# The keys' products of a recurrent stage made one pair of steps ahead, with a ring of eight states in place of twelve

## The chip, the cores and the metric

One Trainium2 chip, one of its cores. The metric is the device time of one execution of the program in microseconds; every time below is for this one core. Engines: PE is TensorE (matrix products), PEld its weight loads, DVE VectorE, ACT ScalarE, POOL GpSimd, SP SyncE.

## What is computed

Four layers in a row on a batch of B = 4 rows of L = 512 positions with C = 512 channels: cross attention, two layers of a recurrent kind (time mixing and channel mixing), and a latent attention with an MLP. Only the two recurrent layers touch the change. For every head (32 heads of 16 channels) a state of 16 x 16 runs over the positions:

```python
def step(s, inp):
    k_l, v_l, w_l, r_l = inp
    a = k_l[..., :, None] * v_l[..., None, :]
    out = jnp.einsum('bhs,bhst->bht', r_l, faaaa * a + s)
    s_new = a + w_l[..., None] * s
    return (s_new, out)
_, outs = jax.lax.scan(step, s0, seq)          # then a norm per head, a gate, and Wo
...
x = x + y * g @ Wo.T
xc = _ln(x, ln2_w, ln2_b)                      # channel mixing
...
x = x + rr * (kk @ fWv.T)
```

k, v, w, r and the gate come from matrix products of five mixes of the normed input with its neighbour of the position before.

## The kernel before

The program is four stages one after the other: layer0, the stage rwkv for both recurrent layers, layer3. The change is in rwkv. It works through 8 items (2 layers times 4 batch rows), each of 64 steps, so 512 steps T. One step is one of the 16 value channels j of one of four groups g of 8 heads (128 partitions are the 8 heads times 16 key channels), over all 512 positions at once: VectorE's scan instruction (L1156) computes the state of that channel for all positions, state = decay * state + k*v, and writes it with its start value into slot T % SLOTS of the ring S. What surrounds a step:

- spread(pair), L978, on TensorE: four small products copy the values of two steps over the partitions, into PSUM banks 0 and 1 or 2 and 3 (pair % 2). It waits for VectorE's product of pair - 2, which read the same banks.
- recur(T), L1139, on VectorE: at even T one product for both steps (L1150) of that spread with the keys, into the one tile kvb of two rows; it waits for the scan T-1 to end, since that scan reads kvb. The first scan waits for the product. At T % 4 == 0 the scan also waits until TensorE has read the slots that it overwrites.
- recur(T), L1434, on GpSimd: the state times the receptance (L1441), in place in S.
- first(a), L1295, on ScalarE: start values of four slots; read(a), L992, on TensorE: reads the states of four steps into PSUM bank 4, summed over the key channels.
- group steps, L1003 and others: after the 16 steps of a group, the norm per head and the gate. TAKE_Y takes bank 4, COEF and ADD_Y add the term of faaaa, CENTRE, VAR and RSTD give the norm, TURN_R and SPREAD_R spread it, SCALE_Y and GATE_Y apply it. Each is in turn a few instructions on TensorE, ScalarE, VectorE and GpSimd.

All else of the neighbouring items (front: norm, mixes, four gemms of item + 1; back: W_O, norm, channel mixing of item - 1) is woven between the steps by a planner that runs when the program is built. Order.beside makes one list of events. Within step T stand, in this order: spread of pair T//2 + 1 (even T), first (T % 4 == 0), recur, split, the group steps that are due, units of front and back by a budget, and last the read that is due: read(a) at T = 4a + READ_LAG. The group steps are due at fixed distances, GROUP_AT, from the read that ends the group (T = 16g + 12 + READ_LAG in an item). Every engine runs its own part of this one list, in its order. Matrix tiles other than spreads and reads take turns in three PSUM banks (5 to 7), and a tile waits for the one three before it to be taken out (ring_bank, L968).

In an item of the middle (1 to 6) the units stand so: the shift of the front at T = 1, its mixes xx (L1233) at 3 to 6, lora (L1083) at 9, mixes of decay, key and values (L1072 on TensorE, L1248 on VectorE) at 10 to 14, the gemms W_K, W_V, W_R, W_G and W_O (L1064, L1062) to T = 43, the turn of the back at 45 (L1038), the mixes of channel mixing (L1219) one each at 46 to 53, W_FK at 53 and 54, W_FR at 56 and 57, W_FV at 58 to 60, the norm of the front two items on at 60 and 61. The back of item 6 is alone in item 7: W_O at 23 to 25, W_FK at 40 and 42.

## Time and profile before

| what | value |
|---|---|
| median of 3 runs | 4415.56 us (4415.46 to 4417.91) |
| profiled execution | 4415.84 us, its span 4414.0 us |
| busy, whole span | PE 3817.7, PEld 1822.0, DVE 2834.7, ACT 1528.9, POOL 1730.1 us |
| mean granted clock of PE | 0.923 |
| first and last scan | 936.6 and 2807.7 us from the span's start |
| scan, L1156 | 512 of 1661 ns on average, 1251 to 2371 |
| product with the keys, L1150 | 256 of 1216 ns |
| GpSimd's product, L1441 | 512 of 1523 ns on average |

A row of a timeline gives the start and the duration of an instruction, or from the first start to the last end of several of one kind in a row (x3); in brackets the idle time of the engine before it and what ended it. A fp32 matrix product counts as two or more instructions. PEclk is the share of its full clock that TensorE was granted. For a busy time by stretch the count of instructions stands in brackets.

### The profile page before, as it was taken

What the parts mean: (1) busy time and instruction counts of PE and PEld (TensorE: products, weight loads), DVE (VectorE), ACT (ScalarE), POOL (GpSimd) and SP (SyncE); (2) the same over time, 40 slices, a digit from 0 to 9 for tenths busy, and PEclk for the clock granted to TensorE, in tenths of its full rate; (3) what the DMA queues carried; (4) which work ended last, traced back from release to release, by engine and by line L of the source; (5) the groups of instructions that cost most, each with busy time, mean ns of one, the idle gap of its engine ahead of it and who ended that gap; (6) DMA issues with size and microseconds to landing.
All of it is one profiled execution on the core that took longest, in us unless ns stands there. A gap on an engine that the chain in (4) does not pass through costs nothing. (4 is left out here: it accounts for less than half of the span.)

```text
span 4414.0 us, 45406 instructions
## 1 busy us (share of the span) xinstructions
PE 3817.7 (86%) x15488; PEld 1822.0 (41%) x15488; DVE 2834.7 (64%) x4140; ACT 1528.9 (35%) x3143; POOL 1730.1 (39%) x1471
## 2 busy tenths in 40 slices
PE   6989889778888979888788977689899999999988
PEld 3544445333333433333333432335444544544543
DVE  4776868559887778787887788517605812831760
ACT  5765858212222212222222211115413611731550
POOL 1020110258767667585767676422103202301310
PEclk9999999889898979889898977799999999999999
DMA  5041331211011110201111110143213113212311
GB/s 143 11 93 28 75 57 28 78 43 38 20 39 58 67 57 29 77 19 43 53 39 57 48 48 19 48 180 75 70 45 105 48 62 111 65 48 94 78 41 38
DMA packets 89494, 262.11 MB, mean 59 GB/s; under 512 B 14256, under 2 KB 37680, under 8 KB 72240
## 3 DMA queue, kind: packets, MB, share of 16 engines
q1 hardware_dynamic: 68816, 212.25, 15.1%
q0 software_dynamic: 18432, 37.77, 3.7%
q10 hardware_dynamic: 2016, 9.19, 0.6%
q8 instruction: 124, 2.03, 0.2%
q14 instruction: 106, 0.87, 0.1%
HBM read 209.36 MB, written 49.81 MB: 59 GB/s over the span
## 5 line engine op out<-in xcount | busy, mean ns | idle before, releaser
L1441 POOL TENSOR_TENSOR rw_S<-rw_S,rw_recept 128x512 f32<-128x512 f32 x512 | 774.2, 1523 | 440.5 <-DVE rw_S L1156 431.0
L1156 DVE TENSOR_TENSOR_SCAN rw_S<-rw_decay,rw_s,rw_kv 128x512 f32<-128x512 f32 x512 | 840.0, 1661 | 9.1
L1064 PE MATMUL psum<-rw_xf,rw_w 128*128 128x512 f32 x1280 | 591.4, 611 | 5.5 <-DVE rw_xf L1219 4.7
L988 PE MATMUL psum<-rw_value_parts,rw_pick 32*128 32x512 f32 x1024 | 214.3, 501 | 237.7 <-DVE rw_kv L1150 232.7
L480 ACT ACTIVATE l_p<-l_nz,l_nmax 128x512 f32<-128x512 f32 x512 | 365.8, 717 | 63.7 <-DVE l_nmax L423 62.3
L1951 ACT ACTIVATE l_p<-l_nz,l_nmax 128x1024 f32<-128x1024 f32 x256 | 294.5, 1150 | 261.1 <-DVE l_nmax L1867 251.4
L1064 PEld LDWEIGHTS psum<-rw_xf,rw_w 128*128 128x128 f32 x1280 | 241.6, 195 | 317.4 <-issue 309.0
L301 PE MATMUL psum<-ident,l_p 128*128 128x128 f32 x2048 | 324.2, 283 | 47.8 <-ACT l_pT L469 44.1
L1723 PE MATMUL psum<-ident,l_p 128*128 128x128 f32 x2048 | 318.0, 287 | 40.4 <-ACT l_wv L1941 15.6
L423 DVE CUSTOM_DVE_ANT_0 l_nz<-psum,l_mask 128x512 f32<-128x512 f32 x512 | 331.2, 683 | 11.9 <-PE psum L311 8.3
L301 PEld LDWEIGHTS psum<-ident,l_p 128*128 128x128 f32 x2048 | 243.9, 143 | 201.7 <-ACT l_pT L469 114.9
L1986 POOL TENSOR_TENSOR l_parts<-l_part,l_parts 128x512 fp32r<-128x512 f32 x48 | 60.8, 1268 | 670.4 <-ACT l_parts L1934 670.2
L1723 PEld LDWEIGHTS psum<-ident,l_p 128*128 128x128 f32 x2048 | 232.4, 143 | 213.0 <-DVE l_wv L1849 53.7
L1150 DVE TENSOR_TENSOR rw_kv<-psum,rw_key 128x1024 f32<-128x1024 f32 x256 | 311.4, 1216 | 6.4 <-DVE rw_S L1156 2.6
L1867 DVE CUSTOM_DVE_ANT_0 l_nz<-psum,l_mb 128x1024 f32<-128x1024 f32 x256 | 310.2, 1214 | 3.0 <-PE psum L1736 3.0
L1916 DVE TENSOR_TENSOR rows<-psum,rows 128x512 f32<-128x512 f32 x16 | 9.9, 682 | 420.7 <-PE psum L1805 420.7
L988 PEld LDWEIGHTS psum<-rw_value_parts,rw_pick 32*128 32x128 f32 x1024 | 86.7, 209 | 418.2 <-DVE rw_kv L1150 303.1
L1999 POOL DMA_DIRECT2D l_stack<-q_parts x192 | 96.6, 503 | 396.1 <-PE psum L1736 387.9
L311 PE MATMUL psum<-l_ks,l_qs 96*128 96x512 bf16 x512 | 203.5, 401 | 50.6 <-DMA l_qs<-q_parts 28.8
L1485 POOL TENSOR_TENSOR rw_xf<-rw_xf,rw_xa 128x512 f32<-128x512 f32 x160 | 231.3, 1471 | 39.3 <-DVE rw_xf L1248 39.3
L1797 PE MATMUL psum<-l_oT,l_m 128*128 128x512 f32 x512 | 222.6, 597 | 3.4 <-DVE l_oT L1909 3.4
L1805 PE MATMUL psum<-l_part,l_p 128*128 128x512 f32 x512 | 220.8, 593 | 3.1 <-ACT l_p L1977 3.1
(215 smaller groups left out, 6049.5 us busy)
## 6 DMA issues: line engine op xcount, KB each, us to landing
rw_w<-in_rw_w SPq DMA_DIRECT2D x64, 1024.0 KB, 4.8
l_stack<-k_parts POOLq DMA_DIRECT2D x192, 128.0 KB, 2.6
rows<-x_scratch SPq DMA_DIRECT2D x16, 1024.0 KB, 4.8
k_parts<-l_parts SPq DMA_DIRECT2D x32, 512.0 KB, 2.7
l_part<-in_l_m SPq DMA_DIRECT2D x32, 512.0 KB, 3.3
l_qs<-q_parts SPq DMA_DIRECT2D x96, 128.0 KB, 4.5
l_stack<-q_parts POOLq DMA_DIRECT2D x192, 64.0 KB, 2.4
x_scratch<-rows SPq DMA_DIRECT2D x9, 1024.0 KB, 5.5
```

The costliest lines, as they stand in the source:

```text
L301: mm = pe_.transpose(ps[:, lt * P:(lt + 1) * P], pr[:, N % (3 * LT), s * P:(s + 1) * P], ident[:, :])
L423: dve_.tensor_tensor_reduce(out=nz[:, N % 3, :], in0=bank[N % 3], in1=mask[:, n % LT, :], scale=-1.0, scalar=3.0e38, op0=ALU.add, op1=ALU. ...
L480: act_.activation(pr[:, N % (3 * LT), :], nz[:, N % 3, :], ACT.Exp, scale=-1.0, bias=nmax[:, n:n + 1], accum_out=den[:, n:n + 1]).then_inc ...
L988: mm = pe_.matmul(bank[pair % 2 * 2 + jj % 2], pick[rows, jj // 4, :], value_parts[rows, g % 2, part, :], start=part == 0, stop=part == 1)
L1064: mm = pe_.matmul(ps, weight[:, k, m * P:(m + 1) * P], x[:, k, :], start=k == 0, stop=k == CT - 1)
L1150: dve_.tensor_tensor(kvb[:, :, :], psum[:, pair % 2 * 2 * BANK:(pair % 2 + 1) * 2 * BANK].rearrange("p (a l) -> p a l", a=2), side["key"][ ...
L1156: dve_.tensor_tensor_scan(S[:, T % SLOTS, 1:L + 1], side["decay"][:, g, :], kvb[:, T % 2, :], s0[:, item % B, g, j:j + 1], ALU.mult, ALU.a ...
L1441: pool_.tensor_tensor(S[:, T % SLOTS, 0:L], S[:, T % SLOTS, 0:L], sides[item % 2]["recept"][:, g, :], ALU.mult).then_inc(sem["rS_ready"], 1)
L1485: pool_.tensor_tensor(x, x, xa[:, c, 1:L + 1], ALU.add).then_inc(sem["mixed"], 1)
L1723: mm = pe_.transpose(ps[:, lt * P:(lt + 1) * P], pr[:, (h * LT + lt) % (2 * LT), s * P:(s + 1) * P], ident[:, :])
L1867: dve_.tensor_tensor_reduce(out=nz[:, n % 2, :], in0=psum[:, (n % 2) * 2 * BANK:(n % 2 + 1) * 2 * BANK], in1=mb[:, :], scale=-1.0, scalar= ...
L1951: act_.activation(pr[:, n % (2 * LT), :], nz[:, n % 2, :], ACT.Exp, scale=-1.0, bias=nmax[:, n:n + 1], accum_out=den[:, n:n + 1]).then_inc ...
```

## The change

SLOTS goes from 12 to 8 and READ_LAG from 8 to 5: the ring holds eight states, and the event read(a) stands at T = 4a + 5 and no longer at 4a + 8, the group steps behind it likewise three steps earlier. The tile kvb becomes two tiles (pair % 2). The product of a pair with the keys is a function of its own, key_products; it runs at the odd step ahead of its pair, before that step's scan, and waits for the scan 2 * pair - 3 (the last reader of its tile) instead of the one just before it. The wait for the decays stands at the first step of a group, by itself. The first scan of a pair still waits for the pair's product.

```diff
--- before.py
+++ after.py
@@ -526,8 +526,8 @@
 
 ITEMS = NL * B
 NREC = CT * RS
-SLOTS = 12
-READ_LAG = 8
+SLOTS = 8
+READ_LAG = 5
 AHEAD, MOST = 3, 8.0
 COSTS = {"split": 0.0, "stats": 0.0, "rsqrt": 0.0, "scale": 0.0, "turn": 0.6, "ffn_mix": 0.0, "xx": 0.0, "lora": 3.4, "rank": 3.4, "decay": 0.9,
          "mix": 0.9, "gemm": 3.4}
@@ -829,7 +829,7 @@
         tmb = sb("rw_tmb", [P, L])
         dT = sb("rw_dT", [P, L])
         S = sb("rw_S", [P, SLOTS, L + 1])
-        kvb = sb("rw_kv", [P, 2, L])
+        kvb = sb("rw_kv", [P, 2, 2, L])
         ta = sb("rw_ta", [P, L])
         tb = sb("rw_tb", [P, L])
         hu = sb("rw_hu", [P, 2, P])
@@ -1136,24 +1136,31 @@
                     chain.settle()
                     dve_.tensor_tensor(xw[:, m, :], xw[:, m, :], gamma, ALU.mult).then_inc(sem["late_scaled"], 1)
 
+            def key_products(pair):
+                item, g, j = pair * 2 // NREC, pair * 2 // RS % CT, pair * 2 % RS
+                if j == 0:
+                    dve_.wait_ge(sem["ring_act"], counts("ring_act", "gemm", item, W_K, g))
+                if pair >= 2:
+                    dve_.wait_ge(sem["state_ready"], counts("state_ready", pair * 2 - 3))
+                dve_.wait_ge(sem["spread_mm"], counts("spread_mm", pair))
+                dve_.tensor_tensor(
+                    kvb[:, pair % 2, :, :], psum[:, pair % 2 * 2 * BANK:(pair % 2 + 1) * 2 * BANK].rearrange("p (a l) -> p a l", a=2),
+                    sides[item % 2]["key"][:, g, :].unsqueeze(1).broadcast_to([P, 2, L]), ALU.mult).then_inc(sem["kv_ready"], 1)
+
             def recur(T):
                 item, g, j = T // NREC, T // RS % CT, T % RS
-                side = sides[item % 2]
+                pair = T // 2
+                if T == 0:
+                    key_products(0)
+                if T % 2 == 1 and T + 1 < ITEMS * NREC:
+                    key_products(pair + 1)
+                if j == 0:
+                    dve_.wait_ge(sem["decay_ready"], counts("decay_ready", "decay", item, g))
                 if T % 2 == 0:
-                    pair = T // 2
-                    if j == 0:
-                        dve_.wait_ge(sem["ring_act"], counts("ring_act", "gemm", item, W_K, g))
-                        dve_.wait_ge(sem["decay_ready"], counts("decay_ready", "decay", item, g))
-                    if T:
-                        dve_.wait_ge(sem["state_ready"], counts("state_ready", T - 1))
-                    dve_.wait_ge(sem["spread_mm"], counts("spread_mm", pair))
-                    dve_.tensor_tensor(
-                        kvb[:, :, :], psum[:, pair % 2 * 2 * BANK:(pair % 2 + 1) * 2 * BANK].rearrange("p (a l) -> p a l", a=2),
-                        side["key"][:, g, :].unsqueeze(1).broadcast_to([P, 2, L]), ALU.mult).then_inc(sem["kv_ready"], 1)
                     dve_.wait_ge(sem["kv_ready"], counts("kv_ready", pair))
                 if T >= SLOTS and T % 4 == 0:
                     dve_.wait_ge(sem["read_mm"], counts("read_mm", (T - SLOTS) // 4))
-                dve_.tensor_tensor_scan(S[:, T % SLOTS, 1:L + 1], side["decay"][:, g, :], kvb[:, T % 2, :],
+                dve_.tensor_tensor_scan(S[:, T % SLOTS, 1:L + 1], sides[item % 2]["decay"][:, g, :], kvb[:, pair % 2, T % 2, :],
                                         s0[:, item % B, g, j:j + 1], ALU.mult, ALU.add).then_inc(sem["state_ready"], 1)
 
             def group(e):
```

## Rows read from the trace of the kernel before

**Rows 1.** Busy times by stretch, item 3: stretch, PE, PEld, DVE, ACT, POOL, clock, DMA, GB/s

```profile
1628.60:1877.50 248.90, 216.02 (x701) 89.39 (x701) 198.61 (x188) 54.48 (x106) 173.92 (x120) 0.90 0.13 47
```

**Rows 2.** Busy times by stretch, A, full stretch and B of item 3, same columns

```profile
1612.00:1660.00 48.00, 29.52 (x114) 12.15 (x114) 43.83 (x44) 8.91 (x18) 34.10 (x24) 0.68 0.18 66
...
1660.00:1795.00 135.00, 131.64 (x444) 53.99 (x444) 108.63 (x107) 35.45 (x67) 98.14 (x68) 1.00 0.11 39
...
1795.00:1826.00 31.00, 19.97 (x57) 8.65 (x53) 30.75 (x27) 4.03 (x11) 21.20 (x16) 0.67 0.00 1
```

**Rows 3.** Who waited for whom, recurrent stage: us in total, times, longest us

```profile
PE psum L988 <- DVE rw_kv L1150: 232.7, 61, 8.8
```

**Rows 4.** Timeline of PE in B of item 3: start, us, what, [idle before <-releaser]

```profile
1803.93 1.22 PE L988 MATMUL psum<-rw_value_parts,rw_pick 32*128 32x512 f32 x4 [8.68 <-DVE rw_kv L1150]
...
1809.88 1.22 PE L988 MATMUL psum<-rw_value_parts,rw_pick 32*128 32x512 f32 x4 [1.91 <-DVE rw_kv L1150]
...
1811.03 1.93 PE L999 MATMUL psum<-rw_S,rw_places 128*32 128x512 f32 x8
...
1812.89 12.55 PE L1064 MATMUL psum<-rw_xf,rw_w 128*128 128x512 f32 x24
...
1830.32 10.57 PE L1062 MATMUL psum<-rw_w,rw_xf 128*128 128x512 f32 x24
```

**Rows 5.** Timeline of PE, then POOL, middle of item 3's full stretch

```profile
1723.11 0.73 PE L988 MATMUL psum<-rw_value_parts,rw_pick 32*128 32x512 f32 x4
...
1718.15 4.46 POOL L1441 TENSOR_TENSOR rw_S<-rw_S,rw_recept 128x512 f32<-128x512 f32 x3
```

**Rows 6.** Timeline of PE, DVE and POOL in A of item 4

```profile
1864.28 1.06 PE L1018 MATMUL psum<-rw_headrow,rw_ta 128*128 128x8 f32 x8
...
1888.09 1.22 PE L988 MATMUL psum<-rw_value_parts,rw_pick 32*128 32x512 f32 x4 [4.13 <-DVE rw_kv L1150]
...
1899.54 2.05 PE L1009 MATMUL psum<-rw_ta,rw_hu 128*128 128x512 f32 x2 [0.33 <-issue]
...
1901.38 7.59 PE L1083 MATMUL psum<-rw_xf,rw_w 128*128 128x512 f32 x16
...
1873.09 0.33 DVE L1168 RECIPROCAL rw_rstd<-rw_rstd 128x32 f32<-128x32 f32 x1
...
1874.77 1.28 DVE L1156 TENSOR_TENSOR_SCAN rw_S<-rw_decay,rw_s,rw_kv 128x512 f32<-128x512 f32 x1
...
1899.91 2.11 DVE L1156 TENSOR_TENSOR_SCAN rw_S<-rw_decay,rw_s,rw_kv 128x512 f32<-128x512 f32 x1
...
1873.26 1.09 POOL L1441 TENSOR_TENSOR rw_S<-rw_S,rw_recept 128x512 f32<-128x512 f32 x1 [4.48 <-DVE rw_S L1156]
...
1888.76 5.63 POOL L1441 TENSOR_TENSOR rw_S<-rw_S,rw_recept 128x512 f32<-128x512 f32 x3
```

**Rows 7.** Timeline of DVE, then POOL, in B of item 3

```profile
1795.41 0.35 DVE L1168 RECIPROCAL rw_rstd<-rw_rstd 128x32 f32<-128x32 f32 x1
...
1798.49 1.57 DVE L1219 SCALAR_TENSOR_TENSOR rw_xf<-rw_sx,rw_vec,rw_xa 128x512 f32<-128x512 f32 x1
...
1807.97 0.72 DVE L1219 SCALAR_TENSOR_TENSOR rw_xf<-rw_sx,rw_vec,rw_xa 128x512 f32<-128x512 f32 x1
...
1795.49 4.03 POOL L1479 TENSOR_TENSOR rw_sx<-rw_xa 128x512 f32<-128x512 f32 x4
```

**Rows 8.** Timeline of PE behind A of item 3: the mixes of the values

```profile
1681.84 1.12 PE L1072 MATMUL psum<-rw_tm,rw_w 128*128 128x512 f32 x2 [2.68 <-DVE rw_xf L1248]
```

**Rows 9.** Timeline of DVE in item 7

```profile
2674.76 0.69 DVE L1260 TENSOR_TENSOR rows<-psum,rows 128x512 f32<-128x512 f32 x1 [3.21 <-PE psum L1062]
...
2748.25 0.69 DVE L1178 TENSOR_TENSOR rw_ta<-psum,rw_value 128x512 f32<-128x512 f32 x1 [5.79 <-PE psum L1009]
...
2748.86 1.21 DVE L1150 TENSOR_TENSOR rw_kv<-psum,rw_key 128x1024 f32<-128x1024 f32 x1
...
2750.11 2.52 DVE L1156 TENSOR_TENSOR_SCAN rw_S<-rw_decay,rw_s,rw_kv 128x512 f32<-128x512 f32 x2
```

## The prediction

> **What bounds the kernel now.** I read the table of times and of busy engines first, then the busy times by stretch, then who waited for whom, then the timelines of the stretches that this pointed at. The profiled execution took 4415.84 us, 0.28 us over the median of 4415.56, around a span of 4414.0 us. The change touches the recurrent stage alone: 512 steps in some 1872 us, 42% of the span. [rows 1] show that no engine bounds it: in the 64 steps of item 3 (248.9 us; items 1 to 6 are alike) TensorE is busy for 216 us and VectorE for 199, so each idles while the other works. Items 0 and 7 have half of the matrix products and take 194 us each.
>
> [rows 2] cut item 3 into its parts, and this is the view to learn from. In stretch A (48 us: the last norm, the token shift, its mixes) VectorE is busy 91% and TensorE 62%. Then come 135 us at 98% TensorE. In stretch B (31 us: the mixes of the channel block) VectorE is busy 99% and TensorE 64%. Then TensorE is full again until the next A. Time is won only by shortening VectorE's chain in A and B, by taking TensorE's work out of the two full stretches, or by letting one engine run further ahead of the other at a border. Items 0 and 7 are VectorE's nearly throughout.
>
> [rows 3] give the waits. TensorE waited 232.7 us, 61 times, for a product with the keys (L1150) before a spread. That is what the change attacks. But all of it lies in A, in B and in items 0 and 7, where VectorE is the slow one: TensorE's idle time there is mostly the shadow of VectorE's chain, and there are not 232.7 us to be won.
>
> **The change, part by part.** Below, T is the step in its item.
>
> (1) The product for pair p moves from T=2p to T=2p-1, ahead of that step's scan; none is added. A spread waits for the product of two pairs before, so TensorE may pass one step earlier: in B the spread at 1803.93 waited 8.68 us and the one at 1809.88 1.91 us [rows 4]. The new wait, product for spread at T=2p-1 with a scan queued behind it and GpSimd behind the scan, is covered where VectorE is slow, since a spread is emitted a step ahead and TensorE stands waiting at the next one. Where TensorE is full, VectorE would wait a few us, but there it idles anyway (50 us an item, 248.9 less 198.6 [rows 1]).
>
> (2) The read of four states moves from T=4a+8 to 4a+5. It needs GpSimd's product of step 4a+3, so TensorE may now be some two steps ahead of VectorE there, not five. In the full stretches the cover holds: in item 3 TensorE came to that place at 1723.11, and of the three products begun at 1718.15 the second, which it would need, was done at about 1721 [rows 5], 2 to 3 us to spare. In A it fails: TensorE is at the place at 1888.1, while GpSimd ends the second of the three products begun at 1888.76 at about 1892.5 [rows 6], a wait of some 4 us.
>
> (3) The group norms hang on the reads, so their steps come three steps earlier: COEF from T=9 to 6, VAR and RSTD from 14 to 11, the scaling and gating from 4 to 1, all modulo 16.
>
> B, with its borders. RSTD (3.1 us, from 1795.41 to the mix behind it [rows 7]) leaves for T=43, under full TensorE; SPREAD_R (0.7) and one product (1.2) enter ahead of the fourth mix. The first mix can't begin before its shift is there: the first of the four begun at 1795.49 ends at about 1796.6 [rows 7], 1.9 us before the mix began at 1798.49. So the fourth mix ends at about 1808.7, as now. But TensorE began the big matrix product only at 1812.89, since spread (waiting until 1809.88) and read came first [rows 4]. Now that spread's product is made before the fourth mix and the read falls behind the third tile: start at 1808.7, 4.2 us gained. Given back in the full stretch behind: one read, 1.07 us, and one VAR, 1.06 us [rows 6], which stood in idle time before. Net -2.1 us an item.
>
> A. RSTD (1.7 us, 1873.09 to 1874.77) goes out of VectorE's chain, COEF (0.7) comes in ahead of the fourth mix, the number of products is the same. But scaling now stands on ScalarE and gating on GpSimd (about 1.7 us) ahead of the shift, and GpSimd works there almost without a break. The shifts end 0 to 2 us later, GpSimd's product of T=3 at about 1894.7. Behind it, read (1.93 as in [rows 4]), spread (1.22) and COEF (2.05) at the slow clock [rows 6] end at about 1900.2, where VectorE, ready at about 1897.6, waits 2.6 us. The last mix ends at 1900 to 1902.5 (before, by the scan behind it: 1899.9), and the matrix product behind it begins 0 to 1.1 us later than at 1901.38 [rows 6]; I take 1.1. The read of T=9 then stands behind it (+1.0). Against this, RSTD at T=14 held up a mix for which TensorE waited 2.68 us [rows 8]; it goes, and I take -1.8. Net +0.3 us an item, bounds -2.5 and +6.
>
> Items 1 to 6: (-2.1 + 0.3) x 6 = -11 us.
>
> (4) A hand-over inside VectorE. The product waits for the scan before it and the scan for the product. Product to scan shows 0.04 us from end to start (2748.86 + 1.21 to 2750.11), where an operation without such a wait overlaps the one ahead by 0.08 (2748.25 + 0.69 to 2748.86) [rows 9]. So 0.12 us goes per wait and up to 0.24 us per pair, as both waits now find an instruction in between. In items 0 and 7 that is 64 x 0.24 = 15 us at most. Beside GpSimd, however, scans take up to 2.1 us against 1.28 [rows 6] and start when GpSimd lets them; I take 5.5 us (3 and 2.5), the lower part. Bounds 0 and 15.
> The Trainium skill speaks against this term: "VectorE: DVE Perf Modes", The DRAIN you can't avoid, says that between VectorE's operations a semaphore costs nothing extra. The rows above disagree by 0.12 us a wait; by the page the term is 0 and the sum would be 5.5 us higher.
>
> (5) Item 7: COEF comes off T=41, where it was queued behind three tiles of matrix product and VectorE waited 5.79 us [rows 9]: -5.8. The output projection there begins with the gating and moves three steps ahead with it; VectorE's waits for its tiles, 3.21 us for the first [rows 9], mostly stay: -1.5, bounds 0 and -3. Tail, with part of the last group's norm already done: -1.
>
> The smaller ring costs nothing: a scan needs the read of T-3, which TensorE issues before the spread that the same scan needs anyway.
>
> **Sum** against the execution's own time: 4415.8 - 11 - 5.5 - 5.8 - 1.5 - 1 = 4391 us, 0.56% faster. It compares with the median within 0.3 us.
>
> **The rivals.**
> R1, the gains are given back in A (chance 0.20): GpSimd's order there makes VectorE wait at COEF and at the shifts for 3 us more an item, +18: about 4410 us, no difference. For it: GpSimd's products in a row [rows 6]. Against: half of it hides behind VectorE's own work. To this case belongs also that the products don't come earlier because their spreads are late: then the waits before spreads stay near 233 us.
>
> R2, slower (0.12): the read waits for GpSimd and takes the place of the wait removed. The places are TensorE's queue at T=5, where 4.2 us are missing (above), and at T=13, where the read stands behind GpSimd's row of mixes; I give that one half as much, 2.3 us. If both reach the end, 6.5 x 6 = 39 us: 4430 us. It decides from 4.1 us an item, where the 24.8 us of gains are used up. Against it: at T=5 TensorE has time to spare.
>
> R3, the clock stays up (0.10): the granted clock is 0.67 on average in B, 0.68 in A and 1.00 in the full stretch [rows 2], so in B and A it stands at 1.2 GHz for much of the time and in the full stretch at 2.4; it falls where TensorE idles. The 24 passes of the first three tiles took 12.55 us behind B, and as many took 10.57 later [rows 4]. With reads and spreads slowed alike, some 4 us an item could come back if the idle time in B grows short: 4391 - 24 = 4367 us. Against: TensorE still idles some 7 us in B, now for GpSimd's product.
>
> R4, VectorE and GpSimd get out of each other's way (0.08). A scan beside GpSimd takes up to 2.1 us, alone 1.28, while the product with the keys takes 1.2 us either way. With that product between the scans, GpSimd's of 1.1 us [rows 6] fits under it. If every pair in VectorE's stretches (32 + 32 and 9 in each of six items, 118) saved one such delay of 0.83 us, 98 us would go; half of it: 4342 us. Against: per pair there are two scans and two products of GpSimd, and only one product with the keys to lie under, so one collision stays, as now.
> By the Trainium skill, "SBUF — State Buffer", Who interferes with whom, the later of the two is held up wholly, and R4's saving would be one whole product of GpSimd wherever they no longer meet.
>
> **How the numbers follow.** Forecast 0.50 at 4391, itself from 4375 to 4406 by the bounds of A and of (4); R1 0.20, R2 0.12, R3 0.10, R4 0.08. The range 4350 to 4420 takes in forecast, R1 and R3 and leaves out most of R2 and R4. About 0.2% (8.8 us) is what a measurement can tell from no change: faster 0.68, same 0.20, slower 0.12.
>
> **What would show it.** Right: in B the big product begins right after the fourth mix, 4 us earlier; TensorE's waits before spreads fall from 233 to below 80 us, replaced in A and B by waits of reads for GpSimd; items 1 to 6 last some 2 us less each, item 7 8 to 10 us less. R1: items unchanged, COEF's wait on VectorE in A over 4 us. R2: waits of reads over 60 us, and gaps in the full stretches. R3: the granted clock in B over 0.8 on average. R4: scans of VectorE's stretches mostly near 1.3 us. I am wrong above all if GpSimd's queue in A, or the new order of the matrix tiles in their three banks, makes a chain that I don't see.

## The result, and the profile after

| what | before | after |
|---|---|---|
| median | 4415.51 us (4 runs) | 4451.69 us (4 runs, 4451.02 to 4452.17) |
| ratio, 95% interval | | 1.0081 [1.0066, 1.0097] |
| profiled execution, its span | 4415.84, 4414.0 us | 4451.02, 4449.2 us |
| mean granted clock | 0.923 | 0.916 |
| recurrent stage, start of the first scan to end of the last | 1872.4 us | 1904.6 us |
| items 0, 7 | 194.3, 194.4 us | 195.3, 198.7 us |
| items 1 to 6 together | 1483.6 us | 1510.6 us |

The change makes the kernel 0.81% slower; 4391 us was forecast. Of the 35.2 us that the span grew, 32.2 lie in the recurrent stage: 27.0 in items 1 to 6, where 10.8 of gain were forecast, 4.3 in item 7 (forecast: a gain) and 1.0 in item 0. The lines of VectorE, ScalarE and GpSimd in the stage have moved by 7: the scan stands at L1163, GpSimd's product at L1448. The product with the keys now stands at L1146. TensorE's lines are as before, the spread at L988 and the read at L999.

Who waited for whom on TensorE in the recurrent stage (us in total, times, longest us). The first line is the read's in the kernel before and belongs to [rows 3], the others are after:

```profile
PE psum L999 <- POOL rw_S L1441: 9.9, 2, 9.6
...
PE psum L999 <- POOL rw_S L1448: 214.2, 38, 12.5
...
PE psum L988 <- DVE rw_kv L1146: 19.4, 13, 5.2
PE psum L1013 <- POOL rw_ta L1463: 19.3, 11, 4.3
```

Read the lines together. The wait that the change attacks (L988 for the product with the keys) went from 232.7 us to 19.4, as it was meant to. The wait of the read (L999) for GpSimd's product of the states went from 9.9 us to 214.2. The two add up to 242.6 us before and 233.6 after, so nearly all of this idle time was renamed and not removed.

Busy times by stretch for item 3 after: the item, then stretch A, the full stretch and B, against [rows 1] and [rows 2] (same columns):

```profile
1639.10:1891.10 252.00, 215.29 (x700) 89.88 (x700) 192.11 (x190) 54.22 (x105) 171.24 (x120) 0.89 0.13 46
1622.00:1675.00 53.00, 31.59 (x103) 13.14 (x103) 42.05 (x42) 8.11 (x16) 38.70 (x26) 0.61 0.17 60
1675.00:1806.00 131.00, 127.12 (x421) 52.65 (x420) 100.61 (x106) 33.23 (x64) 88.05 (x63) 1.00 0.10 33
1806.00:1838.00 32.00, 20.67 (x73) 8.95 (x72) 29.55 (x24) 4.81 (x10) 22.48 (x16) 0.73 0.08 31
```

The work is the same (TensorE 215.3 us against 216.0) and VectorE is 6.5 us less busy, yet the item is 3.1 us longer. VectorE now idles in A: 42.0 us of 53.0 busy, against 43.8 of 48.0.

I also cut item 3 at marks of TensorE's timeline: A from the end of the last tile of W_FV to the low-rank product, the full stretch to the back turn, B to the first tile of W_FK, and the second full stretch to the end of W_FV. Before: 38.7, 137.3, 23.2, 49.8 us. After: 41.4, 137.3, 21.3, 52.0. So A lost 2.7, B gained 1.9, the stretch behind B lost 2.2. Cut so in all six items and added up, A and the full stretch behind it grew by 20.9 us and B shrank by 14.3.

Timeline of PE in A of item 3, after (start, us, what, idle before and its releaser):

```profile
1640.97 1.12 PE L1038 MATMUL psum<-ident,rw_xf 128*128 128x128 f32 x4 [3.23 <-DVE rw_tb L1190]
...
1645.40 1.23 PE L988 MATMUL psum<-rw_value_parts,rw_pick 32*128 32x512 f32 x8
1658.35 1.94 PE L999 MATMUL psum<-rw_S,rw_places 128*32 128x512 f32 x8 [11.72 <-POOL rw_S L1448]
1660.22 1.22 PE L988 MATMUL psum<-rw_value_parts,rw_pick 32*128 32x512 f32 x4
1661.37 2.08 PE L1009 MATMUL psum<-rw_ta,rw_hu 128*128 128x512 f32 x2
1663.37 1.22 PE L988 MATMUL psum<-rw_value_parts,rw_pick 32*128 32x512 f32 x4
1666.10 2.05 PE L1013 MATMUL psum<-rw_ta,rw_centre 128*128 128x512 f32 x2 [1.51 <-POOL rw_ta L1463]
1667.94 8.32 PE L1083 MATMUL psum<-rw_xf,rw_w 128*128 128x512 f32 x15
```

Timeline of POOL in the same stretch:

```profile
1643.61 2.16 POOL L1448 TENSOR_TENSOR rw_S<-rw_S,rw_recept 128x512 f32<-128x512 f32 x1 [1.16 <-DVE rw_S L1163]
1645.73 1.27 POOL L1468 TENSOR_TENSOR rw_recept<-rw_recept,rw_gate 128x512 f32<-128x512 f32 x1
...
1647.21 6.31 POOL L1486 TENSOR_TENSOR rw_sx<-rw_xa 128x512 f32<-128x512 f32 x4
1653.49 1.53 POOL L1448 TENSOR_TENSOR rw_S<-rw_S,rw_recept 128x512 f32<-128x512 f32 x1
1654.98 1.26 POOL L1458 TENSOR_TENSOR rw_ta<-rw_recept,rw_key 128x512 f32<-128x512 f32 x1
1656.21 6.87 POOL L1448 TENSOR_TENSOR rw_S<-rw_S,rw_recept 128x512 f32<-128x512 f32 x4
```

The item's first scan is at 1639.1. TensorE arrives at the read of T=5 at 1646.6 (the end of the eight spread passes) and stands there for 11.72 us. What it waits for is the first of the four products at 1656.21, and on GpSimd that product stands behind the gating (L1468), the token shift (L1486) and TAKE_Y's product (L1458). Then COEF (L1009) and CENTRE (L1013), both new at this place, come ahead of the low-rank product (L1083). It begins 28.8 us after the first scan; before it was 23.9 (in item 4, 1901.38 against a first scan at 1877.5 [rows 6]). The 3.23 us ahead of the turn (L1038) are new too: TURN_R and SPREAD_R now come first, and the tile of SPREAD_R holds one of the three shared banks until VectorE has multiplied it (L1190).

Timeline of DVE in A of item 3, after:

```profile
1640.84 1.21 DVE L1146 TENSOR_TENSOR rw_kv<-psum,rw_key 128x1024 f32<-128x1024 f32 x1
1641.97 2.73 DVE L1163 TENSOR_TENSOR_SCAN rw_S<-rw_decay,rw_s,rw_kv 128x512 f32<-128x512 f32 x2
1646.73 1.23 DVE L1146 TENSOR_TENSOR rw_kv<-psum,rw_key 128x1024 f32<-128x1024 f32 x1 [2.03 <-PE psum L988]
...
1663.48 0.69 DVE L1185 TENSOR_TENSOR rw_ta<-psum,rw_value 128x512 f32<-128x512 f32 x1 [2.51 <-PE psum L1009]
1664.09 0.74 DVE L1240 SCALAR_TENSOR_TENSOR rw_xf<-rw_sx,rw_vec,rw_xa 128x512 f32<-128x512 f32 x1
```

COEF (L1185) makes VectorE wait 2.51 us ahead of the fourth mix (L1240). The hand-over inside VectorE is gone: the scan at 1641.97 starts 0.08 us before the product's end (1640.84 + 1.21), where it started 0.04 after it [rows 9].

Timelines of PE, then DVE and POOL, in B of item 3, after, against [rows 4] and [rows 7]:

```profile
1820.39 1.93 PE L999 MATMUL psum<-rw_S,rw_places 128*32 128x512 f32 x8 [9.49 <-POOL rw_S L1448]
...
1826.53 13.04 PE L1064 MATMUL psum<-rw_xf,rw_w 128*128 128x512 f32 x24 [0.71 <-DVE rw_xf L1226]
...
1813.58 1.40 DVE L1226 SCALAR_TENSOR_TENSOR rw_xf<-rw_sx,rw_vec,rw_xa 128x512 f32<-128x512 f32 x1 [2.45 <-POOL rw_sx L1486]
...
1825.66 0.72 DVE L1226 SCALAR_TENSOR_TENSOR rw_xf<-rw_sx,rw_vec,rw_xa 128x512 f32<-128x512 f32 x1
...
1810.03 2.15 POOL L1448 TENSOR_TENSOR rw_S<-rw_S,rw_recept 128x512 f32<-128x512 f32 x1 [1.16 <-DVE rw_S L1163]
...
1812.40 4.48 POOL L1486 TENSOR_TENSOR rw_sx<-rw_xa 128x512 f32<-128x512 f32 x4
```

The big matrix product (1826.53) begins right behind the fourth mix (1825.66 + 0.72), as forecast. But the mixes began late: the first waited 2.45 us for the shift, and the shift stood behind a product of GpSimd (1810.03 to 1812.18). Counted from the back turn, the first mix began 8.4 us behind it where the forecast had 6.9, and the fourth ended 21.2 us behind it where it had 19.0. So B gained 1.9 us and not 4.2.

### The profile page after: what moved, and what is told of

Its sections match the earlier page's. It is cut to its first block and busy times, and to the rows that moved or that the text cites. A ratio compares the mean times of both kernels' runs of the same rounds, so it can differ in the third digit from the quotient of the medians.

```text
span 4449.2 us, 45376 instructions
## 1 busy us (share of the span) xinstructions
PE 3818.4 (86%) x15488; PEld 1826.4 (41%) x15488; DVE 2792.4 (63%) x4140; ACT 1527.8 (34%) x3143; POOL 1720.7 (39%) x1471
## 5 line engine op out<-in xcount | busy, mean ns | idle before, releaser
L1448 POOL TENSOR_TENSOR rw_S<-rw_S,rw_recept 128x512 f32<-128x512 f32 x512 | 765.7, 1506 | 427.5 <-DVE rw_S L1163 422.1
L1163 DVE TENSOR_TENSOR_SCAN rw_S<-rw_decay,rw_s,rw_kv 128x512 f32<-128x512 f32 x512 | 837.3, 1655 | 0.1
L999 PE MATMUL psum<-rw_S,rw_places 128*32 128x512 f32 x1024 | 167.4, 715 | 214.4 <-POOL rw_S L1448 214.2
L1146 DVE TENSOR_TENSOR rw_kv<-psum,rw_key 128x1024 f32<-128x1024 f32 x256 | 309.1, 1208 | 56.8 <-PE psum L988 56.8
L988 PE MATMUL psum<-rw_value_parts,rw_pick 32*128 32x512 f32 x1024 | 202.1, 499 | 22.1 <-DVE rw_kv L1146 19.4
```

The source lines that it names most:

```text
L1146: dve_.tensor_tensor(kvb[:, pair % 2, :, :], psum[:, pair % 2 * 2 * BANK:(pair % 2 + 1) * 2 * BANK].rearrange("p (a l) -> p a l", a=2), si ...
L1163: dve_.tensor_tensor_scan(S[:, T % SLOTS, 1:L + 1], sides[item % 2]["decay"][:, g, :], kvb[:, pair % 2, T % 2, :], s0[:, item % B, g, j:j ...
L1448: pool_.tensor_tensor(S[:, T % SLOTS, 0:L], S[:, T % SLOTS, 0:L], sides[item % 2]["recept"][:, g, :], ALU.mult).then_inc(sem["rS_ready"], 1)
```

## The experiments

Theory L: a read five steps behind waits for GpSimd in TensorE's queue and holds the next spread, and with it VectorE's products. Theory G: the group norms' earlier steps cost. Theory S: the ring of eight costs. In the expected texts theory 1 is L and G together, theory 2 blames the products' new place, 1a is G and 1b is L; theories A and B come with h3 and h4. Each ratio is to the kernel before, with its 95% interval.

**Four first runs.** The kernel before leaves no room for a second tile of products beside a ring of twelve. I took it from the weights of the mixes, whose 128 rows are zeros but for 32:

```diff
-w2 = sb("rw_w2", [P, NF, C])
+w2 = sb("rw_w2", [P, 2, C])
-pe_.matmul(ps, w2[:, f, c * P:(c + 1) * P], (tm if f < 4 else tmb)[:, :], start=True,
+rows = slice(DM * f % P, DM * f % P + DM)
+pe_.matmul(ps, w2[rows, f // 4, c * P:(c + 1) * P], (tm if f < 4 else tmb)[rows, :], start=True,
```

e0_packed, the kernel before with that edit alone, as a control:

> The kernel before with one tile packed: the second-stage weights of the five mixes lie in 2 rows of blocks and not in 5 (their zero blocks are gone), and each mix multiplies 32 rows and not 128. It makes 6144 bytes of room per partition for the next run and is its control. Every theory expects the time of before within 0.1% (4411 to 4420 us): a product of 512 columns takes TensorE the same time with 32 rows as with 128 (spreads of 32 rows take a like time per column).

Measured 4467.76 us, 1.0124 [1.0108, 1.0139]. The control is 52 us slower than the kernel that it was to stand for. The busy times of its full stretch of item 3 show how (the kernel before has 1.00 in the clock's column, [rows 2]), and the timeline of PE in it:

```profile
1660.00:1795.00 135.00, 132.95 (x368) 51.44 (x369) 100.41 (x96) 26.12 (x51) 94.10 (x65) 0.84 0.07 24
...
1674.44 7.42 PE L1073 MATMUL psum<-rw_tm,rw_w 32*128 32x512 f32 x13
...
1684.35 2.08 PE L1013 MATMUL psum<-rw_ta,rw_centre 128*128 128x512 f32 x2
...
1697.58 4.53 PE L1073 MATMUL psum<-rw_tm,rw_w 32*128 32x512 f32 x8
1702.04 6.22 PE L1099 MATMUL psum<-rw_dT,rw_dw 128*128 128x512 f32 x8
```

TensorE is 98% busy there and was granted 0.84 of its clock. CENTRE, behind the first row of narrow mixes, took 2.08 us, its time at 1.2 GHz (1.12 in the full stretch of the kernel before), though TensorE had not idled for more than 0.32 us since 1665.02. The eight passes at L1099 took 6.22 us, and 3.60 in the kernel before. So runs with this edit can only be set against one another.

e1_products_only: that edit and the change's products, with SLOTS = 12 and READ_LAG = 8.

> The products with the keys a pair ahead in two tiles, but the ring of twelve and the reads eight steps behind, as before (room from the packed tile). Theory 1, the loss comes from the reads and what hangs on them: this gains, 4390 to 4410 us, with the waits of spreads for products down from 233 to under 100 us and none for GpSimd in their place. Theory 2, the loss comes from the products' place, which holds up a scan and with it GpSimd: 4430 to 4450 us.

Measured 4441.88 us, 1.006 [1.0045, 1.0075]. By its number it lies in the range of theory 2, but that range was set against the kernel before; against its control it gains 25.9 us.

e2_ring_only: the kernel before with two constants, so the group norms' steps move too.

```diff
-SLOTS = 12
-READ_LAG = 8
+SLOTS = 8
+READ_LAG = 5
```

> The ring of eight and the reads five steps behind (with the group steps three steps earlier), but the products with the keys at their old place in one tile. Theory 1: all of the loss and what the products had gained on top, 4450 to 4475 us. Theory 2: near before, 4405 to 4425 us.

Measured 4478.3 us, 1.0145 [1.013, 1.016], 3 us above the range of theory 1: 63 us lost by these constants where the products stay at their old place. The loss is in this half of the change; the new products take 27 of it back.

e3_groups_late: the change, with the group norms' steps back at their old places.

```diff
-self.groups.append([a // 16, a // 4 % CT, 0, at])
+self.groups.append([a // 16, a // 4 % CT, 0, at + 3])
```

> The changed kernel, with reads five steps behind, but the group steps due where they were before the change (three steps after the read that closes the group). It parts theory 1. Theory 1a, the loss is in the group steps that came to stand ahead of the front's turn, its last mix and its first matrix product in stretch A: most of the 36 us go, 4405 to 4425 us. Theory 1b, the loss is in the reads that wait for GpSimd: it stays, 4440 to 4455 us, and the waits of reads for GpSimd stay near 214 us.

Measured 4428.37 us, 1.0029 [1.0017, 1.004], between the ranges of 1a and 1b: 23 of the 36 us are gone. Theory G holds for that much, and 13 us above the kernel before remain.

**Clean controls.** To be rid of the packed weights, the products are written into the ring's own slots and scanned in place, which needs no tile of products at all:

```diff
-kvb = sb("rw_kv", [P, 2, 2, L])
-    kvb[:, pair % 2, :, :], psum[...
+    S[:, pair * 2 % SLOTS:pair * 2 % SLOTS + 2, 1:L + 1], psum[...
-dve_.tensor_tensor_scan(S[:, T % SLOTS, 1:L + 1], ..., kvb[:, pair % 2, T % 2, :],
+dve_.tensor_tensor_scan(S[:, T % SLOTS, 1:L + 1], ..., S[:, T % SLOTS, 1:L + 1],
```

e5_in_ring: this, SLOTS = 12, READ_LAG = 8.

> The change's order of the products with the keys alone, on the ring of twelve read eight steps behind. The room for them is made without packing: each product is written straight into the two slots of the ring that its scans then overwrite in place. If making the products a step earlier gains by itself what it gained against the packed control (26 us), this takes 4388 us against 4414 of the kernel before, bounds 4382 to 4396. If those 26 us were only the packed kernel's lowered clock coming back, it takes 4405 to 4414. If a scan that reads the slot it writes is slower, the mean of a scan rises above 1.66 us and the time is above 4414.

Measured 4403.55 us, 0.9972 [0.996, 0.9984]: 12 us faster than before, not 26, and just below the range of the rival, 4405 to 4414. More than half of what the products had gained against the packed control was not theirs.

e6_in_ring_old_place: as e5, with the product at its old place (`if T % 2 == 0: key_products(pair)`).

> Control for the run before it: products written into the ring's slots and scanned in place, but made at their old place, ahead of the even step's own scan. Nothing else differs from the kernel before, so I expect 4414 us, within 6. The difference to the run before it is the price of the product's place alone: 26 us by the theory that the place gains what it gained against the packed control, under 9 us by the rival that it was the clock.

Measured 4409.16 us, 0.9989 [0.9979, 0.9998]. The product's place is worth 5.6 us, nearer to the rival; the executions of the two lie close (4398.1 to 4407.0 and 4404.7 to 4419.8), so the size is uncertain by some microseconds. In the profiles it shows in item 0 (194.0 to 188.4 us), while items 1 to 6 are alike in sum (1473.3 and 1473.2). Cut at the marks, those six items gained 18.3 us in B by the product's place and lost 15.3 in A and the full stretch behind it, and some more behind B. The control is not quite the kernel before, either: with no tile of its own its product no longer waits for the scan ahead of it. Whether the 6.4 us between before and e6 come from that or from the scan in place was not told apart.

e7_in_ring_lag5: as e5 with READ_LAG = 5, the group norms' steps following.

> Products ahead in a ring of twelve, but reads five steps behind instead of eight, with the group norms coming three steps earlier as in the change. The ring's size and the reads' distance are told apart. Theory: the loss of the change is the reads' distance and what hangs on it, while the size of the ring costs nothing, so this takes about what the change takes, 4445 to 4455 us, with some 200 us of TensorE's waits for GpSimd's products. Rival: the small ring costs it (scans held until a slot is read), then 4388 to 4400 us.

Measured 4451.94 us, 1.0081 [1.0066, 1.0096], the time of the change (4451.69) to 0.3 us, with a ring of twelve. Theory S falls: the ring's size and the tile of products, which both differ between the two, together cost nothing. The waits agree too (in the kernels of this part TensorE's lines and the product with the keys stand one line higher, GpSimd's product three):

```profile
PE psum L998 <- POOL rw_S L1445: 214.0, 38, 12.5
```

e8_in_ring_lag5_groups_late: as e7, group norms at their old steps.

> As the run before it, with the steps of the group norms back at the places they had in the kernel before (three steps later). Theory: the group norms' places are worth 22 to 23 us, as between the change and the same change with them late (4451.7 and 4428.4), so 4423 to 4432 us, and the 14 us or so above the kernel before, with the 26 of the products added, some 40, are the reads' distance alone. Rival, groups harmless once the ring is large: equal to the run before it.

Measured 4427.54 us, 1.0026 [1.0017, 1.0035]. So the change can be walked in steps: products in the ring -12.0 (4403.55 against 4415.51), the reads' five steps +24.0 (e8 less e5), the norms' steps +24.4 (e7 less e8), ring and tile -0.3, together +36.2. Such a chain of differences always closes; what it tests is that the last step is near nothing. The sizes hold in this order, with the norms' steps priced at reads five behind.

The profiled executions tell in which items the steps lie (us, one execution each):

| kernel | item 0 | items 1 to 6 | item 7 |
|---|---|---|---|
| before | 194.3 | 1483.6 | 194.4 |
| e5: products ahead | 188.4 | 1473.2 | 192.9 |
| e8: reads five behind too | 203.2 | 1483.5 | 194.5 |
| e7: norms three steps earlier too | 195.6 | 1510.7 | 198.7 |
| the change | 195.3 | 1510.6 | 198.7 |

The reads' distance costs 14.8 us in item 0 and 10.3 in the six items of the middle. The norms' steps cost 27.2 in the middle and give 7.6 back in item 0. The same spans show in the busy times of item 0, e5 and then e8: VectorE idles for 28.1 us of it with reads five behind, and for 6.8 with reads eight behind.

```profile
936.70:1125.10 188.40, 159.88 (x539) 64.35 (x539) 181.62 (x153) 40.75 (x82) 156.56 (x101) 0.88 0.08 28
...
935.70:1138.90 203.20, 163.37 (x534) 65.83 (x534) 175.08 (x153) 39.84 (x82) 155.83 (x101) 0.85 0.07 26
```

In stretch A the reads' distance costs nothing by itself. Timelines of PE in A of item 3, first scan at 1614.7 in e5 and at 1636.2 in e8:

```profile
1629.56 1.22 PE L987 MATMUL psum<-rw_value_parts,rw_pick 32*128 32x512 f32 x4 [6.85 <-DVE rw_S L1145]
...
1639.93 3.46 PE L1082 MATMUL psum<-rw_xf,rw_w 128*128 128x512 f32 x5
...
1652.02 1.94 PE L998 MATMUL psum<-rw_S,rw_places 128*32 128x512 f32 x8 [7.54 <-POOL rw_S L1445]
...
1661.44 4.03 PE L1082 MATMUL psum<-rw_xf,rw_w 128*128 128x512 f32 x5
```

In e8 the read of T=5 waits 7.54 us for GpSimd, and yet the low-rank product begins 25.2 us after the first scan, as in e5, and A lasts 39.5 us in both. What delays the low-rank product is norms ahead of it: it begins 28.8 us after the first scan in the change, and 25.9 in h3 (below), where CENTRE alone is moved behind it.

**Dose and place.** g3_lag6: e5 with READ_LAG = 6, group norms at their old steps.

> A dose between: products written into a ring of twelve, read six steps behind, group norms at the steps of the kernel before. Eight behind gave 4403.6, five 4427.5. Theory: TensorE waits at a read for GpSimd's product of the fourth state, and one step more of distance is worth one step of VectorE's and GpSimd's time in the stretches where they are late, so the 24 us shrink by more than half: 4408 to 4416 us, and TensorE's waits for GpSimd's products fall from over 200 us to below 80. Rival, each step counts alike: 4419.

Measured 4401.67 us, 0.997 [0.9957, 0.9983]: the 24 us are gone wholly between five and six, more than the theory allowed (4408 to 4416). TensorE's waits of reads for GpSimd fall from 195.5 us (e8), though not below 80:

```profile
PE psum L998 <- POOL rw_S L1445: 87.3, 26, 8.3
PE psum L987 <- DVE rw_S L1145: 73.1, 34, 5.8
```

At five the read of T=5 stands ahead of the spread emitted behind T=5; at six it stands behind that spread. Who feels it is VectorE, whose products wait for the spreads; its waits, e5 and then e8 (29.8 us in g3):

```profile
DVE rw_S L1145 <- PE psum L987: 30.3, 18, 4.4
...
DVE rw_S L1145 <- PE psum L987: 46.0, 25, 3.0
```

h2_read_behind_spread moves only the read behind that spread, in the change, reads still five behind:

```diff
     self.events.append(("spread", T // 2 + 1))
+self.reads(T - 1)
 ...
-self.reads(T)
```

> The change with one thing moved: in TensorE's queue the read of four states stands behind the next spread instead of ahead of it; every other instruction and the group norms' steps stay. Theory of the queue's place (a read that waits for GpSimd holds the spread behind it, and with it VectorE's next products): the 24 us of the reads' distance go, 4428 us, bounds 4422 to 4434, and TensorE's waits at reads for GpSimd fall from 214 us to below 80. Rival (it is the distance as such, GpSimd is just late): 4445 to 4452.

Measured 4435.73 us, 1.0047 [1.0032, 1.0062]: 16 us, just outside the bounds for all 24, and the reads' waits fell to 137.6 us (with 74.8 for products), not below 80. The queue's place is a cause by itself. How much of the 24 us it carries is not told, as they were priced with the norms late and the 16 with the norms early, and i1 below shows that such gains don't add.

g4_in_ring_groups_later: e5, group norms two steps later than in the kernel before.

> Products ahead in the ring of twelve, read eight steps behind (4403.6), with the group norms' steps two later than there. The change moved them three earlier and that cost 23 to 24 us. If their places matter by what they stand in front of, there is no reason for a slope: I expect 4400 to 4415 us, with COEF and CENTRE behind the low-rank product and RSTD at T=16, off the mixes of the time block. Rival, each step later gains 8 us: 4388.

Measured 4427.53 us, 1.0029 [1.0019, 1.0039]. A miss: two steps later cost as much as three earlier. Both directions from the old places lose. In item 3 stretch A shrank from 39.5 us (e5) to 35.4, but the full stretch behind it grew from 138.9 to 140.2 and B from 20.4 to 24.4.

g1_last_half_late and g2_first_half_late: the change with half of the steps back.

```diff
-GROUP_AT = (1, 5, 5, 8, 10, 10, 14, 15, 16, 16)
+GROUP_AT = (4, 5, 5, 8, 13, 13, 17, 18, 19, 19)   (g1)
+GROUP_AT = (4, 8, 8, 11, 13, 13, 14, 15, 16, 16)  (g2)
```

> The change, but of the group norms' steps the last six (VAR, RSTD, TURN_R, SPREAD_R, SCALE_Y, GATE_Y) and TAKE_Y go back to their steps of the kernel before, three later; COEF, ADD_Y and CENTRE stay early. All ten late gave 4428.4. Theory: most of those 23 us come from SPREAD_R, SCALE_Y and GATE_Y standing at T=0 and 1, where the turn waits for the bank and VectorE for scaled rows, and some 8 from CENTRE ahead of the low-rank product: so 4436 us, bounds 4431 to 4441. Rival, CENTRE and COEF ahead of the low-rank product are the whole of it: 4448 to 4453.

> The counterpart: COEF, ADD_Y, CENTRE, VAR and RSTD three steps later than in the change, TURN_R, SPREAD_R, SCALE_Y and GATE_Y early. Theory: 8 of the 23 us go, 4444 us, bounds 4439 to 4448; TensorE's turn in stretch A of item 3 still waits some 3 us behind SPREAD_R's bank. Rival: 4428 to 4432, if CENTRE and COEF are the whole of it.

Measured 4515.73 us, 1.0227 [1.0212, 1.0243], and 4433.44, 1.0041 [1.0026, 1.0056]. Neither can be read as meant. In g1 TAKE_Y, whose product GpSimd makes, is only one step ahead of COEF, which reads it. Its waits on TensorE show a line of 84.7 us that the change doesn't have; the profile names no releaser, so that it is TAKE_Y's product is a reading of the order:

```profile
PE psum L1009 <- issue: 84.7, 31, 7.1
```

With g2 TURN_R came one step behind RSTD (TensorE waited 14.3 us for it in item 3), and still 18 of the 23 us were gone. So I made two narrower runs. h3_centre_behind_lora moves CENTRE alone: `GROUP_AT = (1, 5, 5, 9, 10, 10, 14, 15, 16, 16)`.

> The change with CENTRE one step later, so that it stands behind the low-rank product and not ahead of it. In stretch A of item 3 CENTRE waited 1.51 us and took 2.05. Theory A (CENTRE ahead of the low-rank product is what the group norms' places cost in items 1 to 6): 3 us in each of six items, 4433 us, bounds 4429 to 4438. Theory B (SPREAD_R and the scaling ahead of the turn cost it): 4447 to 4453.

Measured 4437.05 us, 1.005 [1.0033, 1.0067]: 14.6 us, and A of item 3 shrank from 41.4 to 38.4 us. Theory A holds. In the profile items 1 to 6 give 18.4 us, the three an item of the theory, and items 0 and 7 lose 4.8 and 1.9. h4_scaling_behind_turn moves SPREAD_R, SCALE_Y and GATE_Y, and with them the back's units in item 7 by one step: `GROUP_AT = (1, 5, 5, 8, 10, 10, 14, 17, 17, 17)`.

> The change with SPREAD_R, SCALE_Y and GATE_Y at T=2 (modulo 16), behind the turn at T=1 and the first rows that VectorE scales, instead of at T=0 and 1 ahead of them. Theory B: the turn no longer waits 3.2 us for the bank that SPREAD_R holds, and the token shift on GpSimd is no longer behind the gating: 3 us in each item, 4432 us, bounds 4428 to 4440. Theory A: 4447 to 4453.

Measured 4444.22 us, 1.0068 [1.0053, 1.0083]: 7.5 us, less than theory B said; the median is below what theory A allowed, though one of the four executions (4448.96) is not. And it isn't the wait that theory B named. The 3.23 us ahead of the turn are gone in item 3, but A still lasts 41.4 us, and the low-rank product begins 28.8 us after the first scan, as in the change: the read of T=5 now waits 12.13 us. What changed there is B, 20.1 us against 21.3. So this place is a small cause, and how it works stays open.

i1_all_places has h2, h3 and h4 together:

> The change, ring of eight and reads five steps behind, with the three moves of places together: the read behind the next spread in TensorE's queue, CENTRE behind the low-rank product, and SPREAD_R, SCALE_Y and GATE_Y behind the turn. Alone they gave 16.0, 14.6 and 7.5 us. If they are separate causes they add: 4451.7 - 38.1 = 4414 us, bounds 4409 to 4419. If they take away the same wait in stretch A, the sum falls short: 4422 to 4436.

Measured 4425.55 us, 1.0026 [1.0015, 1.0038]: 26 us of the 38, in the range for one shared wait. The gains overlap. Even with all three the read of T=5 in A waits 11.23 us for GpSimd.

h1_ring8_lag6_groups_late, the version to keep, moves both the reads and the norms: the change with READ_LAG = 6 and `at + 2` for the groups.

> The change with its ring of eight and its two pairs of products, but read six steps behind instead of five and with the group norms at the steps of the kernel before. Theory (the loss is the reads' five steps and the norms' earlier steps, the ring's size costs nothing): as the same in a ring of twelve, 4402 us, bounds 4397 to 4407. Rival, a ring of eight holds the scans once reads come later: a scan then waits for the read two steps behind it, VectorE shows waits for reads, 4410 to 4425.

Measured 4400.54 us, 0.9967 [0.9956, 0.9979]: 15 us faster than before and 51 faster than the change, with the change's own small ring, and 1.1 from g3, its like with a ring of twelve. Its waits, where the change had 214.2 and 19.4:

```profile
PE psum L999 <- POOL rw_S L1448: 87.8, 26, 8.8
PE psum L988 <- DVE rw_kv L1146: 73.6, 34, 5.8
```

## Why the prediction was wrong

The forecast of 4391 us was 61 us too low, and the time lies above the range and above R2's 4430 too. The step that failed is the balance of stretch A, "+0.3 us an item", with the list under (3) that fed it: over items 1 to 6 A and the full stretch behind it grew by 20.9 us, where 1.8 were forecast. By the runs, the group norms' earlier steps put 19.0 us there (e7 against e8) and the products' place 15.3 (e5 against e6), which it had gained in B. Over the whole of items 1 to 6 the products' place came out even and the norms' steps cost 27.2 us; moving CENTRE alone gave 18.4 of them back (h3). Second comes B (14.3 us gained, 25.2 forecast). And the sum had no term for the reads' distance in item 0, 14.8 us (e8 against e5).

- **(1) The product made earlier.** The waits came out as said: those before spreads fell to 19.4 us (forecast: below 80). The time did not: what B gained A and the full stretches gave back (e5 against e6), where the forecast let VectorE's new waits in the full stretches cost nothing. It is a small gain, 5.6 us between these two, all in item 0.
- **(2) The read at T=5, "a wait of some 4 us".** Measured 11.72. TensorE came 7.5 us after the first scan where 10.6 was taken (1888.1), and GpSimd's product was done 19.2 us after it, where 15.0 was taken (1892.5). I had let GpSimd's queue slip in working out COEF (1894.7 for the same product) but not here. That this wait alone would not lengthen A was right: e8 has it with 7.54 us, and A is as long as in e5. The low-rank product began 28.8 us after the first scan in the change and 25.2 in e8, and CENTRE is 2.9 us of that (25.9 in h3). By e8 less e5 the distance costs 24.0 us in all, 10.3 in items 1 to 6, where the forecast gave it 1 us an item, and most of the rest in item 0, where it gave nothing. R2 had the right kind of mechanism, the wait that takes the place of the one removed, and was given 0.12. Its 39 us for items 1 to 6 were too much for the reads alone, and its 4430 us fell short because it left out the norms' places. Why the distance costs at all is in part argued: a spread behind a waiting read is late for VectorE's next product, and VectorE's waits for spreads rose from 30.3 us to 46.0.
- **(3) The list of moved steps was short.** It named COEF, VAR, RSTD, scaling and gating. It left out TAKE_Y, which moved from T=5 to 2, so that its product of 1.26 us on GpSimd stands ahead of the product that the read needs; and CENTRE, from T=12 to 9, where it stands ahead of the low-rank product (1.51 us of waiting and 2.05 of work). h3 prices CENTRE's place at 14.6 us. TURN_R and SPREAD_R were not reckoned with for the bank, 3.23 us ahead of the turn; but that omission cost A nothing, by h4.
- **COEF's wait on VectorE**, forecast 2.6 us, measured 2.51. The hit is luck: TensorE's end of COEF and VectorE's readiness both came 1.7 to 1.8 us later than forecast, counted from the first scan (24.4 for 22.7, 21.9 for 20.1). The start of the low-rank product missed by 3.8 us (28.8, with 25.0 forecast). 0.7 of them were there when the fourth mix ended (25.7 for 25.0), the other 3.1 are CENTRE.
- **B**, in item 3 forecast -4.2 us ahead and +2.1 behind, measured -1.9 and +2.2. The order of events was right. The term mis-sized is the time of the first mix, which took the shift's start of the old timeline, while GpSimd had a product of 2.15 us in front of it. That is 1.5 of the 2.3 us; the rest came between the first mix and the fourth.
- **(4) The hand-over**, forecast 5.5 us with bounds 0 and 15. The scan starts 0.12 us earlier behind the product, as read from [rows 9]; moving the product's place gained 5.6 us between e6 and e5. That the size fits is luck: the forecast had 3 us in item 0 and 2.5 in item 7, and in the profiles item 0 gained 5.6 and item 7 lost 0.5 (192.4 to 192.9). That pair also holds whatever else the place changes, and e6 already lacks one of the two waits.
The Trainium skill's sentence in "VectorE: DVE Perf Modes", The DRAIN you can't avoid, by which a semaphore between VectorE's operations costs nothing extra, doesn't hold on these rows: 0.04 us of gap with the wait, 0.08 of overlap without.
- **(5) Item 7**, forecast some 10 us less, measured 4.3 more. VectorE's waits for COEF's tiles fell there from 5.8 us to 3.2, but the reads' waits on TensorE in that item are 41.2 us, against 39.1 for products before: the same renaming as elsewhere. The norms' steps cost 4.2 us there (e7 against e8), where the term reckoned with a gain from them.
- **The ring costs nothing:** right, by e7 against the change and h1 against g3.
- **The forecast's own range,** 4375 to 4406, does not come from the bounds that it names. A at its upper bound of +6 us an item makes 34 us, so 4425, and with (4) at 0 it is 4431; at the lower bounds it is 4365. A of item 3, at +2.7 us with its full stretch unchanged, lay within its bounds. A range drawn from them would have reached past the 4420 that was given, though not to the time measured.
- **R1**'s sign (COEF's wait over 4 us) didn't show, **R3**'s neither (B at 0.73, not over 0.8), and **R4**'s neither (scans 1655 ns on average, 1661 before).

Still open: what of the reads' distance h2 didn't give back, why it falls mostly on item 0, and why the three moves of i1 add up to 26 us and not 38. That the same product on GpSimd bounds all of them is argued from its 11.23 us wait and was not tested.

## What to carry to other kernels

When a wait is taken away from an in-order queue, list what else stands in that queue within the new freedom and ask what each of those is waiting for: here TensorE's waits at spreads and reads were 242.6 us before and 233.6 after, under another name. Then price each wait by what it delays, not by its length: in stretch A 7.54 us of it delayed nothing (e8), while one step put ahead of the low-rank product cost 3 us an item. Where a constant moves a chain of dependent steps, write down every step of the chain with its new neighbours on every engine, the small ones and the banks they hold included; one step's place (CENTRE) was worth 18 us in items 1 to 6, where the whole change was forecast to bring 11. A dose between the old value and the new one is cheap, and here it was half of the answer: with the norms back at their old steps, six steps instead of five turned 13 us of loss (e3) into 15 of gain (h1).

## What the runs showed of the hardware that was not expected

Taking zeros out of a matrix product made the kernel slower. In e0_packed the mixes multiply 32 rows instead of 128, with the same count of instructions (15488). The span's mean granted clock fell from 0.923 to 0.904 (0.904 in e1_products_only too, with the same edit), in the full stretch of item 3 from 1.00 to 0.84 at about the same busy time (131.64 and 132.95 of 135 us), and the whole took 52 us more. A row of full-height passes right behind the narrow ones (L1099) ran at 6.22 us against 3.60. That a busy TensorE keeps its clock at 2.4 GHz isn't what these rows show.
By the Trainium skill, "TensorE: Matmul & The Clock Gate", Part 1: The HAM clock gate, a busy array is granted 2.4 GHz and an idle one 1.2; the stretch of e0_packed disagrees, at 98% busy and 0.84 granted. Whether it is the rows in use or something else that goes with them was not told apart.
